# Two transformer layers on one core: another order of work in the last layers, three batches' residual rows kept on chip, gathers combined by halves

**Profile.** One profiled execution on the slowest core, in us unless ns is written; L12 is line 12 of the kernel. 1 busy time (PEld: TensorE's weight loads), 2 busy tenths in 40 slices (PEclk: granted clock), 3 DMA queues, 4 the chain that ended last, 5 costly groups with the idle time before them and its releaser, 6 DMA issues.

```text
span 658.5 us, 10435 instructions
## 1 busy us (share of the span) xinstructions
PE 518.3 (79%) x3538; PEld 417.7 (63%) x3538; DVE 414.7 (63%) x1048; ACT 275.5 (42%) x587; POOL 297.5 (45%) x394
## 2 busy tenths in 40 slices
PE   3658789877888888888797869995267989988976
PEld 2434456555565665647486769885157888877875
DVE  4643647656576676756567647894456777777652
ACT  2426363633727365551633436753022334323322
POOL 4355523615546261630433546793666544533200
PEclk9667879997999999997999889998588999999987
DMA  8700010110201010010064345333411011100000
GB/s 296 308 2 16 3 33 0 50 18 1 65 1 34 17 34 18 17 33 2 4 233 117 113 82 159 104 97 123 142 48 33 13 36 49 49 17 11 8 17 32
DMA packets 32020, 40.10 MB, mean 61 GB/s; under 512 B 9856, under 2 KB 28032, under 8 KB 31072
## 3 DMA queue, kind: packets, MB, share of 16 engines
q1 hardware_dynamic: 26304, 25.83, 12.0%
q0 software_dynamic: 4432, 9.33, 5.5%
q10 hardware_dynamic: 1232, 4.26, 1.9%
HBM read 27.25 MB, written 12.03 MB: 60 GB/s over the span
## 4 chain that ended last, share of the span: by engine, by line
PE 43%; DVE 25%; ACT 12%; issue 6%; POOL 6%; DMA 4%; another core or an unknown queue 1%; SPq 0%; ACTq 0%; DVEq 0%; POOLq 0%
PE bank_p L1410 4%; PE bank_c L1511 3%; ACT pT L870 3%; DVE nmx L1100 3%; PE bank_s L1540 3%; PE bank_c L1492 3%; PE bank_p L1414 3%; PE bank_g L1414 3%; PE bank_s L1410 2%; PE bank_p L1416 2%; PE bank_p L1415 2%; ACT fT_hi L790 2%; DVE fhd L1393 2%; PE bank_g L1416 2%; PE bank_g L1415 2%
## 5 line engine op out<-in xcount | busy, mean ns | idle before, releaser
L870 ACT ACTIVATE pT<-bank_s 128x512 f32<-128x512 f32 x128 | 69.5, 596 | 38.7 <-PE bank_s L1540 37.9
L1100 DVE TENSOR_REDUCE nmx<-bank_c 128x2 f32<-128x512 f32 x70 | 48.0, 685 | 31.9 <-PE bank_c L1511 25.4
L570 POOL TENSOR_TENSOR rt<-raw,rope_sb 128x384 f32<-128x384 f32 x14 | 14.0, 1000 | 91.7 <-ACT raw L802 85.9
L680 POOL DMA_INDIRECT xt<-h_rows,tb_x x39 | 38.7, 992 | 35.3 <-DMA tb_x<-row_ids 15.1
L1511 PE MATMUL bank_c<-kT,qT 64*128 64x256 f32 x140 | 35.7, 336 | 20.0 <-DVE nmx L1100 19.3
L1511 PEld LDWEIGHTS bank_c<-kT,qT 64*128 64x128 f32 x140 | 21.5, 191 | 39.7 <-DVE nmx L1100 32.5
L1540 PE MATMUL bank_s<-qT,kT 64*128 64x512 f32 x128 | 36.6, 515 | 9.8 <-ACT pT L870 6.5
L1100 DVE TENSOR_REDUCE nmx<-bank_s 128x2 f32<-128x512 f32 x53 | 34.3, 682 | 13.8 <-PE bank_s L1511 9.1
L733 POOL DMA_INDIRECT yg<-y_rows,row x32 | 31.6, 987 | 18.4 <-DMA y_rows<-yt 9.8
L1021 DVE TENSOR_TENSOR mh_lo<-bank_s,mh_hi 128x512 fp32r<-128x512 f32 (+1 forms) x42 | 27.2, 647 | 18.4 <-ACT mh_hi L790 18.3
L1492 PE MATMUL bank_c<-pT,vv 128*32 128x256 f32 x512 | 35.5, 396 | 1.4 <-ACT pT L870 1.2
(11 more groups left out here) (300 smaller groups left out, 1794.9 us busy)
## 6 DMA issues: line engine op xcount, KB each, us to landing
y_rows<-yt SPq DMA_DIRECT2D x39, 128.0 KB, 2.0
we_raw<-in_w_e SPq DMA_DIRECT2D x4, 1216.0 KB, 14.5
xL<-in_x SPq DMA_DIRECT2D x8, 256.0 KB, 3.1
xW<-in_x SPq DMA_DIRECT2D x8, 256.0 KB, 2.8
h_rows<-hB SPq DMA_DIRECT2D x8, 256.0 KB
x_mid<-xW SPq DMA_DIRECT2D x8, 256.0 KB, 2.4
xB<-x_mid SPq DMA_DIRECT2D x8, 256.0 KB, 4.6
out_y<-xB SPq DMA_DIRECT2D x8, 256.0 KB, 2.1
```

What stands on the lines that cost most here:

```text
L680: ops.indirect_dma_start(xt[i % 4][:, :], None, h_d[:, :], bass.IndirectOffsetOnAxis(ap=tb_x[:, i:i + 1], axis=0)).then_inc(m_in[i % 4], 16)
L870: ops.activation(probs(a, h, tc), bS[h], ACT.Exp).then_inc(a_exp, 1)
L1100: ops.tensor_reduce(dst, first_bank(b, u).rearrange("p (st n) -> p st n", st=NT), AX.X, ALU.max, negate=True).then_inc(a_max, 1)
```

**Timings so far.**

- median of 3 runs: 657.09 us (655.61 to 659.2)
- profiled execution: 660.32 us, span 658.5 us
- busy: TensorE / VectorE / ScalarE / GpSimd: 518.3 / 414.7 / 275.5 / 297.5 us
- last matmul group of the expert tiles issued: about 455 us
- first combination of expert outputs: 467.48 us
- product of keys and values, as the chain has it, three steps in a row: 541.02, 561.37, 581.72 us
- last residual addition of the mix: 633.35 us

**Computes.**

```python
x = x + attn0(layernorm(x)); x = x + mixture_of_experts(layernorm(x))      # layer 0: 8 batches x 256 tokens x 256
# layer 1, which the kernel's last part computes, batch by batch:
h = layernorm(x)
Q, K, V = split(h @ W_in.T + b_in)
Q, K = rope(Q), rope(K)                        # the first 128 of 256 features are rotated
A = sum_over_tokens(K / max(norm(K), 1e-12) * V)
x = x + h + (A * Q) @ W_out.T + b_out
h = layernorm(x)
x = x + (sigmoid(h @ q(w1).T) * (h @ q(w2).T)) @ q(w3).T     # q: weights rounded to -1, 0, 1
```

**Modification.** VectorE's two middle turns of K move up, behind the first hidden chunk; TensorE computes the second half of keys and values right behind the first; GpSimd takes the norms of the keys ahead of the addition of the normed rows. The residual rows of batches 5 to 7 stay in the buffers `xW` and are not written to `x_mid`; those of batches 0 to 2 are read back during the expert tiles into buffers free by then, and those of 3 and 4 behind them. Gathers go by halves of a batch, with a semaphore for each half, and each half is combined and its statistics taken by itself. Some semaphores are merged.

```diff
-DRAIN_SYNC = "IIIIIwIIIBsBIIIWBIIIuIBIBIBSBIIIBIBIIBIBIBBIBIBIIIBBIIIBBBIBBIBBIIBBIBBIBBBBBBBBBBB"
+DRAIN_SYNC = "IIIIIwIIIBBIIIWBIIIIBIBIBBIIIBIBIIBIBIBBIBIBIIIBBIIIBBBIBBIBBIIBBIBBIBXBXBXBBBBBBBB"
 PATTERN_B = {
-    "tensor": "GGFKYFKFYKFKKNNKGF",
-    "scalar": "GGFKYFKFYKFKKNNKGF",
-    "vector": "GFYFGFYKKKKNKNGKFF",
-    "gpsimd": "GGYYKKKKKKGNNFFFFF",
+    "tensor": "GGFKKYFFYKFKKNNKGF",
+    "scalar": "GGFKKYFFYKFKKNNKGF",
+    "vector": "GFYKKKKKFGFYNNGKFF",
+    "gpsimd": "GKKKGYYKKKGNNFFFFF",
 }
-            xB = [sb(f"xB{i}", NT * D, F32, inner) for i in range(BATCHES)]
+            xB = [xL[0], xL[1], hB] + [sb(f"xB{i}", NT * D, F32, inner) for i in range(MID, BATCHES - MID)]
+            xB += [xW[b % MID] for b in range(BATCHES - MID, BATCHES)]
...
+            def mid_back(b):
+                if b < 2:
+                    sp.wait_ge(a_h, at(BATCHES, NT, 0))
+                elif b == 2:
+                    sp.wait_ge(h_out, 16 * BATCHES)
+                sp.wait_ge(xs_out[b % MID], 16 * (b // MID + 1))
+                if b >= 4:
+                    sp.wait_ge(xb_in[b % 4], 16 * (b // 4))
+                sp.dma_start(v2(xB[b], NT), xs_b[b]).then_inc(xb_in[b % 4], 16)
...
             sp.wait_ge(m_dn, NTILE)
-            for b in range(BATCHES):
-                sp.wait_ge(xs_out[b % MID], 16 * (b // MID + 1))
-                if b >= 4:
-                    sp.wait_ge(xb_in[b % 4], 16)
-                sp.dma_start(v2(xB[b], NT), xs_b[b]).then_inc(xb_in[b % 4], 16)
+            for b in range(MID, BATCHES - MID):
+                mid_back(b)
...
-                for k in range(TOPK):
-                    for t in range(NT):
+                for t in range(NT):
+                    for k in range(TOPK):
...
             def keys(b):
-                for _ in range(3):
-                    yield
-
+                yield
+                yield
                 pool.wait_ge(b_ssm, b + 1)
                 ops.tensor_tensor(krn[:, :], ssm[:, :], mhalf[:, :], ALU.pow).then_inc(b_krn, 1)
+                yield
                 pool.wait_ge(b_qev, b + 1)
...
+            def weighted(b, k, t):
+                x = v2(xB[b], NT)[:, t, :]
+                return ops.scalar_tensor_tensor(out=x, in0=yg[b % 2][:, (k * NT + t) * D:(k * NT + t + 1) * D], scalar=gate_w(b, k, t),
+                                                in1=x, op0=ALU.mult, op1=ALU.add)
+
             def results(b):
...
-                for k in range(TOPK):
-                    for t in range(NT):
-                        ins = ops.scalar_tensor_tensor(out=v2(x, NT)[:, t, :], in0=y[:, (k * NT + t) * D:(k * NT + t + 1) * D],
-                                                       scalar=gate_w(b, k, t), in1=v2(x, NT)[:, t, :], op0=ALU.mult, op1=ALU.add)
-                    ins.then_inc(b_comb, 1)
-                    dve.wait_ge(b_comb, at(b, 2, k + 1))
-                stats("attn", x)
+                st = stat["attn"][0]
+                for t in range(NT):
+                    dve.wait_ge(gat[b % 2 * NT + t], 16 * TOPK * (b // 2 + 1))
+                    link(weighted(b, 0, t))
+                    weighted(b, 1, t).then_inc(b_comb, 1)
+                    dve.wait_ge(b_comb, at(b, NT, t + 1))
+                    ins = ops.bn_stats(st[:, 6 * t:6 * t + 6], v2(x, NT)[:, t, :])
+                link(ins)
+                moments("attn")
```

More of the change, by code:

```diff
@@ L297, in build @@
         m_ps, m_hi, m_lo, m_up, m_th, m_hid, m_dn, m_y = (sem(f"m_{n}") for n in ("ps", "hi", "lo", "up", "th", "hid", "dn", "y"))
-        q_abs_act, q_abs_dve, q_tot, q_thr, q_neg, q_w, q_hi, q_lo = (sem(f"q_{n}") for n in ("abs_act", "abs_dve", "tot", "thr", "neg", "w", "hi", "lo"))
+        q_abs, q_tot, q_thr, q_neg, q_hi, q_ready = (sem(f"q_{n}") for n in ("abs", "tot", "thr", "neg", "hi", "ready"))
         prep_dve = sem("prep_dve")
         GATES, ROW_NUMBERS, BIASES = TOPK, TOPK + 1, TOPK + 2
-        xb_in, gat, o_out = ring("xb_in", 4), ring("gat", 2), ring("o_out", 4)
+        xb_in, gat, o_out = ring("xb_in", 4), ring("gat", 2 * NT), ring("o_out", 4)
         b_comb, b_h, b_kv, b_kvev, b_ssq, b_q, b_qev, b_krn, b_qrot, b_qr, b_kvp, b_A, b_y, b_at, b_xh, b_x = (
@@ L474, in mid_out @@
                 sp.dma_start(xs_b[b], v2(xW[b % MID], NT)).then_inc(xs_out[b % MID], 16)
-                if b + MID < BATCHES:
-                    sp.wait_ge(xs_out[b % MID], 16 * (b // MID + 1))
-                    sp.dma_start(v2(xW[b % MID], NT), x_b[b + MID]).then_inc(xw_in[b % MID], 16)
+                sp.wait_ge(xs_out[b % MID], 16 * (b // MID + 1))
+                sp.dma_start(v2(xW[b % MID], NT), x_b[b + MID]).then_inc(xw_in[b % MID], 16)
             def rows_out(b):
@@ L513, in next_ids @@
                 load_ids(i)
-            ids, back = itertools.count(), itertools.count()
+            def mid_back(b):
[3 more added lines that the diff above has]
+                    sp.wait_ge(h_out, 16 * BATCHES)
+                sp.wait_ge(xs_out[b % MID], 16 * (b // MID + 1))
+                if b >= 4:
+                    sp.wait_ge(xb_in[b % 4], 16 * (b // 4))
+                sp.dma_start(v2(xB[b], NT), xs_b[b]).then_inc(xb_in[b % 4], 16)
+            ids, back, mids = (itertools.count() for _ in range(3))
             for c in DRAIN_SYNC:
@@ L520, in _ @@
                     rows_back(next(back))
-                elif c in "suS":
-                    mid_out(BATCHES - 3 + "suS".index(c))
+                elif c == "X":
+                    mid_back(next(mids))
                 else:
@@ L707, in part_lo @@
                     pool.wait_ge(q_hi, i + 1)
-                    ops.tensor_tensor(wb_lo[:, c], wb_raw[:, c], wb_hi[:, c].bitcast(F32), ALU.subtract).then_inc(q_lo, 1)
+                    ops.tensor_tensor(wb_lo[:, c], wb_raw[:, c], wb_hi[:, c].bitcast(F32), ALU.subtract).then_inc(q_ready, 1)
                 part_lo(0)
@@ L729, in gather @@
                     pool.wait_ge(b_comb, at(b - 2, 2, 2))
-                for k in range(TOPK):
-                    for t in range(NT):
+                for t in range(NT):
+                    for k in range(TOPK):
                         c = (b * TOPK + k) * NT + t
                         ops.indirect_dma_start(yg[b % 2][:, (k * NT + t) * D:(k * NT + t + 1) * D], None, ye_d[:, :],
-                                               bass.IndirectOffsetOnAxis(ap=row[:, c:c + 1], axis=0)).then_inc(gat[b % 2], 16)
+                                               bass.IndirectOffsetOnAxis(ap=row[:, c:c + 1], axis=0)).then_inc(gat[b % 2 * NT + t], 16)
             pool.wait_ge(m_dn, NTILE)
@@ L940, in prep @@
                         c = slice(j * TW + i * FPAD, j * TW + (i + 1) * FPAD)
-                        ops.activation(w12q[:, c], t12[:, c], ACT.Abs, accum_out=asum[:, 2 * j + i:2 * j + i + 1]).then_inc(q_abs_act, 1)
+                        ops.activation(w12q[:, c], t12[:, c], ACT.Abs, accum_out=asum[:, 2 * j + i:2 * j + i + 1]).then_inc(q_abs, 1)
                         yield
@@ L1026, in stats, with moments @@
                 link(ops.bn_stats(st[:, 6:12], v2(x, NT)[:, 1, :]))
+                moments(n)
+            def moments(n):
+                st, mv, _, _ = stat[n]
                 hold()
@@ L1263, in prep @@
                     c = slice(i * FPAD, (i + 1) * FPAD)
-                    ops.tensor_reduce(asum[:, 4 + i:5 + i], t3[:, c], AX.X, ALU.add, apply_absolute_value=True).then_inc(q_abs_dve, 1)
+                    ops.tensor_reduce(asum[:, 4 + i:5 + i], t3[:, c], AX.X, ALU.add, apply_absolute_value=True).then_inc(q_abs, 1)
                     yield
@@ L1308, in prep @@
                     ops.scalar_tensor_tensor(out=w, in0=src, scalar=thr[:, j:j + 1], in1=w.bitcast(F32),
-                                             op0=ALU.is_gt, op1=ALU.subtract).then_inc(q_w, 1)
+                                             op0=ALU.is_gt, op1=ALU.subtract).then_inc(q_ready, 1)
                     yield
@@ L1320, in transposed @@
                 split(bS[0], hi, lo, t_hi, n, t_lo)
+            def weighted(b, k, t):
+                x = v2(xB[b], NT)[:, t, :]
+                return ops.scalar_tensor_tensor(out=x, in0=yg[b % 2][:, (k * NT + t) * D:(k * NT + t + 1) * D], scalar=gate_w(b, k, t),
+                                                in1=x, op0=ALU.mult, op1=ALU.add)
             def results(b):
-                x, y = xB[b], yg[b % 2]
-                dve.wait_ge(xb_in[b % 4], 16 * (b // 4 + 1))
-                dve.wait_ge(gat[b % 2], 16 * TOPK * NT * (b // 2 + 1))
+                x = xB[b]
+                if b < BATCHES - MID:
+                    dve.wait_ge(xb_in[b % 4], 16 * (b // 4 + 1))
+                else:
+                    dve.wait_ge(o_xs, b + 1)
                 if b == 0:
                     dve.wait_ge(prep_dve, GATES)
-                for k in range(TOPK):
-                    for t in range(NT):
```

(13 more changed lines are left out.)

**Estimate beforehand.** One loop through VectorE was taken to bound a step, not TensorE. From 657 us, plus 19 for six full steps, plus 3 for the two steps before them, minus 3 at the start: 676 us, range 667 to 684.

**Effect.** The kernel now needs 3.5% more time.

The kernel after takes 681.54 us (678.94 to 682.63, four runs), the kernel before 656.35 us in the same comparison: a ratio of 1.035, with a 95% interval of 1.030 to 1.041. It is 25 us slower; 676 us was forecast, within 667 to 684. The ratios in this document compare runs in the fast state alone and are not quotients of the medians given beside them (here that quotient is 1.038).

A forecast was written before the change was run, and what follows sets the result against it.

The forecast's parts named there:

- the loop through VectorE binds a step: Last layers' steady part: one loop through VectorE sets TensorE's waits, about 2 us of each 20.35 us step.
- The rival: Last layers: VectorE's order doesn't bind, added work falls into its idle 4.8 us a step; near 645 us; chance of faster 0.07.
- a sixth full step at 3.1 us: Last layers: six full steps were counted, each net 3.1 us longer, 19 us together.
- 0.8 us for ScalarE's second copy of keys and values: First half of the loop: ScalarE copies the second key half earlier, so the mixed rows' rounding comes 0.8 us later.
- 0.2 us for the added links: First half of the loop: the combination by halves adds about 0.2 us of links.
- The rotation and the product of keys and values at 1.5 us each: VectorE, first half of the loop: both moved ahead of the residual addition, delaying it by 1.5 + 1.5 us.
- 0.85 us back in the second half of the loop: Second half of the loop: the matmul that sums the product no longer waits for it, 0.85 us back a step.
- About 3 us back at the start: Start of the last layers: fewer reloads beside the gathers and combination by halves give back about 3 us.
- the two steps ahead of them: Ahead of the six full steps: the one batch step before them adds about 2.4 us, the first about 0.5.
- a last step forecast at 3.1 us: Last of the six steps counted as full, each forecast net 3.1 us longer.

**Why the prediction came near, and where its terms missed.**

The kernel became 25 us slower, a ratio of 1.035; 676 us was forecast and 681.5 measured. Against the median of nineteen later runs of the kernel before, 660.6 us, it is 21 us slower, and the forecast had a difference of 19. The main cause is the new order of VectorE. It rotates the keys (1.4 us) and multiplies them by the values (0.8 us) ahead of the second and third hidden chunks, so all of it stands ahead of the residual addition, for which TensorE's down projection and the second norm wait. Undoing all orders and keeping everything else of the change gave a kernel 0.8% faster than before (ratio 0.992, interval 0.988 to 0.997). Undoing the orders of VectorE and GpSimd alone gave 1.004, against 1.035 with them. The two were undone together; the added time stands in VectorE's rows, where the residual addition follows the low part of the mixed rows by 7.5 us in place of 5.2.

The account of a full step, each line from one of these kernels, in us:

| | step | added |
|---|---|---|
| before | 20.35 | - |
| buffers and combination by halves, old orders | 20.6 | 0.2 |
| with the new orders of TensorE and ScalarE | 21.35 | 0.8 |
| with the new orders of VectorE and GpSimd, TensorE kept busy in its wait | 23.55 | 2.2 |
| the kernel after, TensorE idle in that wait | 24.7 | 1.2 |

Point by point:

- **That the loop through VectorE binds a step, and not TensorE, which is busy 18 of 20 us: right.** What was put on VectorE ahead of the addition, 2.2 us, lengthened the step at full clock by 2.2 us, though VectorE was idle for a quarter of it. The rival, that the added turns would fall into that idle time, held in no full step. It held in the one step that has no batch to combine: there the low part of the mixed rows and the addition stood 7.0 us apart before and 6.8 after, and the step grew by only 0.7 us. The prediction had counted it as a sixth full step at 3.1 us.
- **0.8 us for ScalarE's second copy of keys and values ahead of the rounding of the mixed rows, and 0.2 us for the added links: right.** With the old orders and the rest of the change a step was 0.2 us longer, and with the new orders of TensorE and ScalarE on top another 0.8.
- **The rotation and the product of keys and values at 1.5 us each: the product was mis-sized, it takes 0.8,** and the rotation 1.4, as the rows of the kernel before have it. The old row of 1.54 us was taken beside GpSimd's rotation of the queries. Moved away from it, the pair of instructions takes 0.88 us, 0.8 of it before the next one starts. The norm's two scalings, now beside that rotation, take 1.27 us and took 0.73, so most of what one row gained the other lost. In the last batch, where GpSimd has no rotation to do, they take 0.73 us still. The Trainium skill, "SBUF — State Buffer", section "Who interferes with whom", says that a VectorE instruction with two inputs in SBUF contends with a GpSimd instruction that reads SBUF, as do VectorE's two-port modes; the trace agrees for the product, which has two such inputs, with 1.54 against 0.88 us.
- **0.85 us back in the second half of the loop, since the sum over the product need not wait for it: it didn't come.** From the addition to the product with the queries took 8.3 us before and 8.2 us in the kernel whose TensorE was kept busy, so at full clock nothing came back. TensorE's wait of 0.8 us for the product is gone. In its place the norm takes 0.5 us longer, and the transposes of the next batch wait 0.6 us for the low part of this one, which lies in the same PSUM block; that wait had been hidden behind the other. This error and that of the product cancel nearly: 3.1 us a step were forecast from the orders and links, and 3.2 measured at full clock.
- **The clock was not in the sum: the term that is missing.** The longer order leaves TensorE idle for 3.9 us ahead of the down projection, where it had been 0.9. Behind that wait the granted clock falls from 1.00 to 0.50, which is 1.2 GHz, for half or more of the 24 matmuls of the projection, which then start 0.21 us apart instead of 0.12; from first to last start it takes 4.1 to 5.1 us instead of 2.85. With 28 matmuls that nothing reads in that wait, the clock stays at 1.00 and a full step takes 23.55 us instead of 24.7, 1.2 us less. The totals of these two kernels point the same way, but their intervals overlap; the steps show it. The Trainium skill, "TensorE: Matmul & The Clock Gate", section "What's actually happening", has a gate that halves the engine's clock when it has been idle; the trace agrees in the slowest step, with a granted clock of 0.50 in the projection and 1.00 again 2 us behind it.
- **About 3 us back at the start: right in size.** The first product with the queries comes 3.9 us earlier, but 1.2 us of that is a first gather that was issued earlier, a time that varies by 10 us between executions. Counted from the first gather it comes at 28.1 us in place of 30.8, 2.7 us earlier. The second half of the first batch is combined 6.6 us behind that gather, where the whole batch was combined from 9.1 us on. How much of it is due to fewer reloads beside the gathers and how much to the halves was not separated. GpSimd's queue of gathers held the first scale back by 1.5 us.

The two profiled executions differ by 20.9 us, where the terms summed to 19. The term left out, 1.2 us in each of five full steps, and 1.2 us more in the two steps ahead of them than forecast, stand against a last step forecast at 3.1 us that cost 0.7, an end that was 1.7 us shorter and a start 0.9 us better. The end is shorter by luck of the clock: the very last down projection took 5.0 us from first to last start in the execution of the kernel before and 2.8 in that of the kernel after, behind the same wait of 3.0 us. So the size fits partly by errors that cancel.

**What to carry to other kernels.**

Idle time of an engine in a loop is no room for more work: ask, for each turn that moves, what stands behind it in that engine's order and who waits for that. Here 2.2 us of VectorE's own work, moved 6 to 7 us ahead, made each step 2.2 us longer, since in its old place it had filled waits for other engines. When an order lengthens TensorE's wait, as here from 1 to 4 us, look whether the clock falls and price the work behind the wait for that, too: here 1.2 us a step; and a duration read beside another engine's work isn't the one that holds in a new place.

**What the runs showed of the hardware.**

- More matmuls made the kernel's steps shorter: TensorE busy for 18.3 of 20 us at a granted clock of 1.00 with the 28 unread matmuls, 15.3 to 16.0 us at 0.83 to 0.91 without, with steps of 23.55 and 24.7 us.
- The clock does not always fall in the wait itself, and the length of the wait doesn't settle it. Behind waits of 3.9 us three down projections ran at 0.21 us between starts from their first matmul, and a fourth began at 0.12 and changed after six. With the product alone put back, behind waits of 3.1 us, four changed after 8 to 12 matmuls. Behind a wait of 2.0 us near the end the clock fell in some executions and stayed up in another. Behind waits of 1.6 us it never fell.
- The same two scalings on VectorE took 0.73 or 1.27 us, and the same two products 0.88, 1.27 or 1.54 us in full steps: the shortest time each where little or nothing of it ran beside GpSimd's rotation of the queries, the longer ones beside that rotation.
